# Group averages on VectorE, dense offset products on TensorE, and another order of the first G

**Profiler page.** One profiled execution on the slowest core, in us unless ns is written; L12 is line 12 of the kernel. 1 busy time (PEld: TensorE's weight loads), 2 busy tenths in 40 slices (PEclk: granted clock), 3 DMA queues, 4 the chain that ended last, 5 costly groups with the idle time before them and its releaser, 6 DMA issues.

```text
span 1988.3 us, 29129 instructions
## 1 busy us (share of the span) xinstructions
PE 1977.9 (99%) x10016; PEld 1694.6 (85%) x10016; DVE 1621.5 (82%) x2261; ACT 1003.9 (50%) x1522; POOL 309.3 (16%) x328
## 2 busy tenths in 40 slices
PE   8999999999999999999999999999999999999999
PEld 7888888888888888888888888888888888888887
DVE  7797887978879688796987979788797887969868
ACT  6464454644545455454644546445464454545542
POOL 2030210302102020020201203021020210202001
PEclk8999999999999999999999999999999999999999
DMA  5423425244152431525233342341524315252232
GB/s 201 181 106 118 145 77 198 81 142 158 32 200 84 176 121 53 180 85 200 95 105 131 102 179 100 126 148 58 200 79 155 146 32 200 85 192 104 73 119 75
DMA packets 74203, 250.60 MB, mean 126 GB/s; under 512 B 13184, under 2 KB 14208, under 8 KB 65984
## 3 DMA queue, kind: packets, MB, share of 16 engines
q1 hardware_dynamic: 73488, 248.40, 35.3%
q0 software_dynamic: 688, 1.85, 0.3%
HBM read 209.20 MB, written 40.96 MB: 126 GB/s over the span
## 4 chain that ended last, share of the span: by engine, by line
PE 97%; DMA 1%; DVE 1%; SPq 0%; ACT 0%; POOL 0%; issue 0%; ACTq 0%
PE ps L374 32%; PE ps L375 32%; PE ps L376 32%; DMA pv_lo<-pv_keep 1%; DMA xs_b<-in_x 0%; PE ps L435 0%; DVE bn L259 0%; DMA pv_keep<-tot 0%; SPq L409 0%; ACT xs_a L321 0%; PE ps L287 0%; PE ps L267 0%; ACT xs_b L321 0%; DVE res L340 0%; DVE xs_a L342 0%
## 5 line engine op out<-in xcount | busy, mean ns | idle before, releaser
L374 PE MATMUL ps<-pt_hi,v_hi 128*128 128x512 f32 x1024 | 398.5, 389 | 0.0
L375 PE MATMUL ps<-pt_lo,v_hi 128*128 128x512 f32 x1024 | 398.5, 389 | 0.0
L376 PE MATMUL ps<-pt_hi,v_lo 128*128 128x512 f32 x1024 | 398.3, 389 | 0.0
L374 PE MATMUL ps<-g_hi,h_hi 128*128 128x512 f32 x896 | 348.5, 389 | 0.0
L375 PE MATMUL ps<-g_lo,h_hi 128*128 128x512 f32 x896 | 348.5, 389 | 0.0
L376 PE MATMUL ps<-g_hi,h_lo 128*128 128x512 f32 x896 | 348.5, 389 | 0.0
L374 PE MATMUL ps<-pv_hi,h_hi 128*128 128x256 f32 x896 | 256.1, 286 | 0.1
L375 PE MATMUL ps<-pv_lo,h_hi 128*128 128x256 f32 x896 | 253.6, 283 | 0.0
L376 PE MATMUL ps<-pv_hi,h_lo 128*128 128x256 f32 x896 | 253.5, 283 | 0.0
L1248 POOL PARTITION_ALL_REDUCE tot<-acc x32 | 70.3, 2198 | 1146.1 <-DVE acc L1044 1146.1
L376 PEld LDWEIGHTS ps<-pt_hi,v_lo 128*128 128x128 f32 x1024 | 192.3, 188 | 40.0
(11 more groups left out here) (141 smaller groups left out, 3405.7 us busy)
## 6 DMA issues: line engine op xcount, KB each, us to landing
res<-in_x SPq DMA_DIRECT2D x31, 1024.0 KB, 5.2
pv_hi<-pv_keep SPq DMA_DIRECT2D x16, 1792.0 KB, 7.3
pv_lo<-pv_keep SPq DMA_DIRECT2D x16, 1792.0 KB, 11.2
wm_hi<-wm_keep SPq DMA_DIRECT2D x15, 1792.0 KB, 7.3
wm_lo<-wm_keep SPq DMA_DIRECT2D x15, 1792.0 KB, 11.2
xs_b<-in_x SPq DMA_DIRECT2D x17, 1024.0 KB, 5.0
xs_a<-in_x SPq DMA_DIRECT2D x16, 1024.0 KB, 4.8
ob<-in_x SPq DMA_DIRECT2D x15, 1024.0 KB, 6.9
```

Of the source, the lines that this page charges most:

```text
L374: nc.tensor.matmul(ps[:, bank, cs], lh, rh, start=first, stop=False, skip_group_check=seeded)
L375: nc.tensor.matmul(ps[:, bank, cs], lh, rl, start=False, stop=False, skip_group_check=seeded)
L376: return nc.tensor.matmul(ps[:, bank, cs], ll, rh, start=False, stop=last, skip_group_check=seeded)
```

**Timings so far.**

| | us |
|---|---|
| time, median of 3 (1987.94 to 1991.07) | 1988.79 |
| the profiled execution: own time, span | 1990.04, 1988.3 |
| TensorE busy, VectorE busy, ScalarE busy | 1977.9, 1621.5, 1003.9 |
| TensorE's waits after 60 us that the profile lists | none |
| a 128x512 matmul to the next one, at full and at half clock (first G) | 0.23, 0.43 |
| a 128x256 matmul to the next one (V) | 0.12 |
| granted clock in 30 to 40, 40 to 50, 50 to 60 us | 0.96, 0.52, 1.00 |
| first G: the low half of P5, and of P6, done on VectorE | 38.5, 42.2 |
| first S starts, first V starts on TensorE | 62.98, 101.29 |
| one batch, from V to V on TensorE | 121.3 |

**Task.**

```python
h = _group_norm(x, gn_w, gn_b)                       # x: (16, 512, 32, 32)
qkv = jnp.einsum('bchw,oc->bohw', h, qkv_w) + qkv_b[None, :, None, None]
q, k, v = jnp.split(qkv, 3, axis=1)                  # each to (B, N, C), N = 1024
attn = jax.nn.softmax(jnp.einsum('bnc,bmc->bnm', q, k) / np.sqrt(Cs), axis=-1)
h = jnp.einsum('bnm,bmc->bnc', attn, v)
h = jnp.einsum('bchw,oc->bohw', h, proj_w) + proj_b[None, :, None, None]
return x + h
```

**Modification.** Group averages no longer use TensorE: VectorE transposes the channel sums within blocks of 32, adds groups of 16, spreads the result and transposes back, twice per batch (10 instructions more and 2 evictions less). The offset products become dense: the bias, split in high and low, is broadcast to 128 columns and multiplied with the split weights (12 matmuls of 512 columns each); ScalarE evicts the row, and VectorE takes the columns from it with an identity and a sum. The statistics of batch 0 start when the first half of x is there. In the first G, ScalarE's first seed comes ahead of h's P2 and P6 halves, and VectorE's `g_u4_sum(0)` ahead of P4, P7 and P3. Around the statistics in V, VectorE's order is changed.

```diff
+        def over_groups(dve, b, k, out, scale, offset):
+            nc.vector.transpose(chan_t[:, :], chan[:, :]).then_inc(stat, 1)
+            nc.vector.reduce_sum(gsum[:, :], chan_t[:, :].rearrange("p (g s) -> p g s", s=GS), AX_X).then_inc(stat, 1)
+            nc.vector.tensor_scalar(group_t[:, :].rearrange("p (g s) -> p g s", s=GS),
+                                    gsum[:, :].unsqueeze(2).broadcast_to([P, SQ // GS, GS]),
+                                    scale, offset, ALU.mult, ALU.add).then_inc(stat, 1)
+            nc.vector.transpose(out[:, :], group_t[:, :]).then_inc(stat, 1)
...
-            for j in js:
-                for t in range(CT):
-                    mm = nc.tensor.matmul(ps[:, bank, j:j + 1], w[:, 1, t, j * P:(j + 1) * P],
-                                          vec[:, t:t + 1], start=(t == 0), stop=(t == CT - 1))
+        def offset_product(pe, pair, first, bank):
+            for t in range(CT):
+                left = [v[:, first + t:first + t + 1].broadcast_to([P, P]) for v in (bqkv_hi, bqkv_lo)]
+                mm = product(bank, left, (WS_HI[pair][:, 1, t, :], WS_LO[pair][:, 1, t, :]), t == 0, t == CT - 1)
+            mm.then_inc(vec_mm, 1)
+        def row_to_columns(dve, k, out):
+            nc.vector.tensor_tensor(diag, row, ident[:, :].unsqueeze(1).broadcast_to([P, CT, P]),
+                                    ALU.mult).then_inc(vec_out, 1)
+            nc.vector.reduce_sum(out[:, :], diag, AX_X).then_inc(vec_out, 1)
...
         def pe_setup(pe):
             weight_product(pe, 0)
-            vector_product(pe, raw0, bq, U_BANK, (0, 1))
-            group_mean_mm(pe, 0, NORM_BANK)
-            vector_product(pe, raw0, bq, U_BANK, (2, 3))
-            group_var_mm(pe, 0, NORM_BANK)
+            offset_product(pe, 0, 0, U_BANK)
             weight_product(pe, 1)
...
                 if first and (s, p) == (0, P1):
                     pe.wait_ge(pv_raw, 1)
-                    vector_product(pe, raw1, bv, O_BANK, (0, 1))
-                if first and (s, p) == (0, P5):
-                    vector_product(pe, raw1, bv, O_BANK, (2, 3))
+                    offset_product(pe, 1, 2 * CT, O_BANK)
...
-                    if nxt is not None and (i, p) == (0, P5):
-                        if r == 0:
-                            group_mean_mm(pe, nxt, STAT_BANK)
-                        else:
-                            group_var_mm(pe, nxt, STAT_BANK)
...
             g_seed_u(0)
+            if before is None:
+                h_hi_half(act, b, P2)
+                h_hi_half(act, b, P6)
             g_p5_out(0)
...
             g_u4_sum(0)
+            if before is None:
+                h_lo_half(dve, b, P4)
+                h_s4(dve, b)
+                h_lo_half(dve, b, P7)
+                h_lo_half(dve, b, P3)
...
             g_lo_half(1, P7)
+            if before is None:
+                output_offset(dve)
...
             v_lo_half("c12", 0)
-            running_sum(0, 0)
             v_lo_half("c12", 1)
+            if nxt is not None:
+                group_means(dve, nxt)
+            running_sum(0, 0)
             p_lo_half(0, 0)
+            if nxt is not None:
+                group_variances(dve, nxt)
```

More of the change, by code:

```diff
@@ L97, in group_norm_attention @@
     VPN = len(V_PARTS)
-    V_AT = {p: i + 1 for i, p in enumerate(V_PARTS)}
+    V_HI_AT = {p: i + 1 for i, p in enumerate(V_PARTS)}
+    V_LOWER = sorted(V_PARTS, key=lambda p: p[0] == "low")
+    V_AT = {p: i + 1 for i, p in enumerate(V_LOWER)}
     Q = NT // 2
-    STATS = 2 * CT + 8
+    STATS = 2 * CT + 14
+    SQ = 32
     SUBS = 4
@@ L144, in group_norm_attention @@
         acc, tot = sb("acc", [P, 2, CH]), sb("tot", [P, 2, CH])
-        gavg = sb("gavg", [P, P])
+        ident = sb("ident", [P, P])
+        chan, chan_t, group_t, group = (sb(n, [P, SQ]) for n in ("chan", "chan_t", "group_t", "group"))
+        group_v, gsum = sb("group_v", [P, SQ]), sb("gsum", [P, SQ // GS])
+        gmean, vhalf = group[:, 0:CT], group_v[:, 0:CT]
         gnw, gnb = sb("gnw", [P, CT]), sb("gnb", [P, CT])
         bqkv = sb("bqkv", [P, 3 * CT])
-        bq, bv = bqkv[:, 0:CT], bqkv[:, 2 * CT:3 * CT]
+        bqkv_hi, bqkv_lo = sb("bqkv_hi", [P, 3 * CT], F32R), sb("bqkv_lo", [P, 3 * CT], F32R)
         bp = sb("bp", [P, CT])
@@ L173, in group_norm_attention @@
         wm_kept, pv_kept, wm_in, pv_in = sem("wm_kept"), sem("pv_kept"), sem("wm_in"), sem("pv_in")
[L174 to L175 removed]
+        vec_mm, vec_ev, vec_out = sem("vec_mm"), sem("vec_ev"), sem("vec_out")
+        bqkv_hid, bqkv_lod = sem("bqkv_hid"), sem("bqkv_lod")
+        stat, coef = sem("stat"), sem("coef")
         h_full, h_sum, h_hid, h_lod = sem("h_full"), sem("h_sum"), sem("h_hid"), sem("h_lod")
@@ L252, in channel_stats @@
             if first and part == 0:
-                dve.wait_ge(x_in, 32)
+                dve.wait_ge(x0a_in, 16)
+            if first and part == CT:
+                dve.wait_ge(x0b_in, 16)
             if not first and part == 0:
@@ L259, in channel_stats @@
             nc.vector.bn_stats(bn[:, j, half, :], src).then_inc(stat, 1)
[L261 to L272, removed]
-            dve.wait_ge(stat, at(b, STATS, k + 1))
+        def over_groups(dve, b, k, out, scale, offset):
+            dve.wait_ge(stat, at(b, STATS, k))
+            nc.vector.transpose(chan_t[:, :], chan[:, :]).then_inc(stat, 1)
+            dve.wait_ge(stat, at(b, STATS, k + 1))
+            nc.vector.reduce_sum(gsum[:, :], chan_t[:, :].rearrange("p (g s) -> p g s", s=GS), AX_X).then_inc(stat, 1)
+            dve.wait_ge(stat, at(b, STATS, k + 2))
+            nc.vector.tensor_scalar(group_t[:, :].rearrange("p (g s) -> p g s", s=GS),
+                                    gsum[:, :].unsqueeze(2).broadcast_to([P, SQ // GS, GS]),
+                                    scale, offset, ALU.mult, ALU.add).then_inc(stat, 1)
+            dve.wait_ge(stat, at(b, STATS, k + 3))
+            nc.vector.transpose(out[:, :], group_t[:, :]).then_inc(stat, 1)
@@ L274, in group_deviation, with group_means @@
+        def group_means(dve, b):
+            k = 2 * CT
+            if isinstance(b, int) and b == 0:
+                dve.wait_ge(consts, 2)
+            dve.wait_ge(stat, at(b, STATS, k))
+            nc.vector.reduce_sum(chan[:, 0:CT], bn4[:, :, :, 1], AX_X).then_inc(stat, 1)
+            over_groups(dve, b, k + 1, group, 1.0 / (GS * SUBS), 0.0)
+            k += 5
+            dve.wait_ge(stat, at(b, STATS, k))
             nc.vector.tensor_tensor(dmean[:, :, :], bn4[:, :, :, 1],
-                                    gmean[:, :].unsqueeze(2).broadcast_to([P, CT, SUBS]),
+                                    gmean.unsqueeze(2).broadcast_to([P, CT, SUBS]),
@@ L292, in rsqrt_seed, with group_variances @@
+            nc.vector.reduce_sum(chan[:, 0:CT], dvar[:, :, :], AX_X).then_inc(stat, 1)
+        def group_variances(dve, b):
+            over_groups(dve, b, STATS - 5, group_v, 0.5 / (GS * SUBS), 0.5 * EPS)
             dve.wait_ge(stat, at(b, STATS, STATS - 1))
-            nc.vector.tensor_scalar(rstd[:, :].bitcast(I32), vhalf[:, :].bitcast(I32), -0.5,
+            nc.vector.tensor_scalar(rstd[:, :].bitcast(I32), vhalf.bitcast(I32), -0.5,
                                     float(0x5F3759DF - 0x400000), ALU.mult, ALU.add).then_inc(stat, 1)
@@ L355, in output_offset, with scores_offset @@
         def output_offset(dve):
-            dve.wait_ge(vec_mm, 2)
-            nc.vector.tensor_tensor(obias[:, :], ps[:, O_BANK, 0:CT], bp[:, :], ALU.add).then_inc(vec_out, 1)
+            row_to_columns(dve, 1, obias)
+            dve.wait_ge(small_in, 4 * 16)
+            nc.vector.tensor_tensor(obias[:, :], obias[:, :], bp[:, :], ALU.add).then_inc(vec_out, 1)
+            dve.wait_ge(vec_out, 6)
+        def scores_offset(dve):
+            row_to_columns(dve, 0, gbias)
+            nc.vector.tensor_tensor(tbias[:, :], gbias[:, 2:4], gbias[:, 0:2], ALU.subtract).then_inc(vec_out, 1)
         H_LATE = H_ORDER[-2:]
@@ L421, in weight_product @@
                     if pair == 1 and t == 0 and j == U_BANK - CT:
-                        pe.wait_ge(vec_out, 1)
-                    if pair == 1 and t == 0 and j == NORM_BANK - CT:
-                        pe.wait_ge(stat, STATS - 1)
+                        pe.wait_ge(vec_ev, 1)
                     js = slice(j * P, (j + 1) * P)
@@ L429, in weight_product @@
                         mm.then_inc(wp_mm, 1)
-        def vector_product(pe, w, vec, bank, js):
-            for j in js:
-                for t in range(CT):
-                    mm = nc.tensor.matmul(ps[:, bank, j:j + 1], w[:, 1, t, j * P:(j + 1) * P],
-                                          vec[:, t:t + 1], start=(t == 0), stop=(t == CT - 1))
-            if CT - 1 in js:
-                mm.then_inc(vec_mm, 1)
+        def offset_product(pe, pair, first, bank):
[4 more added lines that the diff above has]
+        def row_to_columns(dve, k, out):
+            dve.wait_ge(vec_ev, k + 1)
```

(97 more changed lines are left out.)

27 lines of the change are left out of this document (10 added, 17 removed).

**Predicted.** TensorE was taken to bound the kernel, unless a feeder then binds. Group averages 6.6 us, plus setup and first G 4.8, less 0.5 for the output offset, gave 10.9 us, so 1977.9 us, range 1973.5 to 1984.0.

**After the run.** The kernel needs nearly the same time, 0.19% less.

| | before | after |
|---|---|---|
| time, median of 19 runs each, us | 1988.87 (1986.98 to 1992.46) | 1985.51 (1983.98 to 1986.86) |
| ratio after to before | | 0.9981, 95% interval 0.9974 to 0.9987 |
| span of the profiled execution, us | 1988.3 | 1983.6 |
| one batch, V to V, us | 121.27 | 120.82 |
| first S starts, first V starts on TensorE, us | 62.98, 101.29 | 63.59, 102.69 |

The account below looks back on a forecast made before the run.

Parts of the forecast that it names:

- a gain of 4.3 us: Setup and first G, up to the first V: 4.8 us gained, less 0.5 us for VectorE's added output offset.
- 0.22 us for each of 30 group averages, 6.6 us: In V, 15 batches: each group average takes 0.34 us where one matmul takes 0.12; removing 30 gains 6.6 us.
- the way to 1997 us: Strongest contrary case: VectorE's longer statistics block costs TensorE 1 us per batch, setup's gain lost; slower had chance 0.04.
- the dense product in the setup: Setup: twelve matmuls, 2.7 us, replace 18.03 to 22.77, giving 2.0 us, plus 1.4 us if the clock stays full.
- the 3 us of waits that the forecast held: First G: VectorE's chain of h binds, so TensorE waits some 3 us in all.
- VectorE's low half of P6 ready near 40.3 us: First G: with statistics some 2 us earlier, this half is ready near 40.3 us, 42.2 before.
- the first G ends at 58.2 us: First G's end: 56.6 at full clock, near 61 with the former half clock; 58.2 taken against 62.98, gaining 4.8 us.
- VectorE's output offset delays the first V by 0.5 us: Start of the first V: it hangs on sums in S, and VectorE's added output offset delays it about 0.5 us.
- The 3.3 us for the second one-column group: First G before the change: the one-column group from 40.72 takes 3.3 us, against 2.7 us dense.

**Why the prediction was wrong.**

**The main cause.** The group averages in V gave what was forecast, 6.7 us, and the rest of the change took back 3 us or so ahead of the first V, where a gain of 4.3 us was forecast, by VectorE's and ScalarE's queues. VectorE works in the first G almost without a break on the halves of h, and what is placed ahead of the last of them (P3) delays the first S by as much: S starts 12.5 us behind P3's low half, in three variants whose P3 is done at 47.0, 48.4 and 49.1 us. The change put the offset's columns (1.6 us) and the early U4 sum ahead of it: it is done at 50.2, 7.8 us behind P6's half, where it was 5.0 us with neither and 6.4 us with the columns alone. Behind P3's half ScalarE's queue holds a seed that TensorE needs, which made a wait of 3.0 us, with half clock after it in the profiled execution. With the one-column offset products and the old order of the first G put back, and the group averages by transposes, VectorE's order in V and the early statistics kept, the kernel took 1981.14 us at a ratio of 0.9960 to the kernel before (0.9946 to 0.9973), against 0.9981 (0.9974 to 0.9987) of the full change. A second trial gave 1982.16 us at 0.9967, with an interval (0.9955 to 0.9979) that overlaps that of the full change.

**Right: 0.22 us for each of 30 group averages, 6.6 us.** V to V fell from 121.27 to 120.82 us. From the first V to the end, all nine traces of kernels with the new averages take 1880.9 to 1881.3 us, against 1887.0 before. The longer block of short instructions on VectorE made TensorE wait nowhere in the loop, and the way to 1997 us, which needed that, did not come. One wait of 0.3 us is new in the last batch.

**Right, but for where it began: the dense product in the setup.** It takes 2.8 us (19.16 to 21.94) where 4.7 were, and the clock stays at full. The second weight product ended at 33.0, 2.0 us earlier than before and not 3.4 (31.7) as forecast, mainly because the first weight product, with more of it at half clock in this execution, ended 1.2 us later. And an earlier end is only as good as what waits for it: TensorE then stood for 0.9 us at P1 and 2.0 us at P6. These are the 3 us of waits that the forecast held, but by luck: the product before ended 1.3 us later than thought, and P6's half came 2.1 us later.

**Wrong: VectorE's low half of P6 ready near 40.3 us.** It was ready at 42.4, against 42.2 before. The statistics did end 1.9 us earlier (18.0 for 19.9), but the short instructions behind them, nine of them and then five, took 5.5 us, where the eight of the kernel before, with TensorE's two averages between them, took 3.4 us (19.95 to 23.31). In VectorE's timeline after:

```profile
18.59 0.19 DVE L273 TENSOR_REDUCE gsum<-chan_t 128x2 f32<-128x32 f32 x1
18.81 0.73 DVE L275 TENSOR_SCALAR group_t<-gsum 128x32 f32<-128x32 f32 x1
19.57 0.21 DVE L279 STREAM_TRANSPOSE group<-group_t 128x32 f32<-128x32 f32 x1
19.82 0.97 DVE L291 TENSOR_TENSOR dmean<-bn,group 128x16 f32<-128x16 f32 x1
20.82 1.22 DVE L295 TENSOR_TENSOR dsq<-dmean 128x16 f32<-128x16 f32 x1
...
22.96 0.18 DVE L275 TENSOR_SCALAR group_t<-gsum 128x32 f32<-128x32 f32 x1
```

GpSimd makes four low halves, 1.3 us each, from 16.95 to 22.0. Within that time a subtraction of 16 columns takes 0.97 us and a product 1.22 us; the like take 0.17 us in V. With the statistics cut to a quarter of the columns VectorE was 1.4 us earlier at their end and no earlier at the chain's, 23.5 us, and the time stayed (ratio 0.9982). The trace of before had shown it, and I had not asked why:

```profile
20.85 0.70 DVE L274 TENSOR_TENSOR dmean<-bn,gmean 128x16 f32<-128x16 f32 x1
21.59 0.17 DVE L278 TENSOR_TENSOR dsq<-dmean 128x16 f32<-128x16 f32 x1
```

The Trainium skill, GPSIMD Engine Reference, section 1. Specifications, says that GpSimd shares its memory interfaces with VectorE and that contention comes with VectorE instructions that have two inputs there or run in a two-port mode; the trace agrees, as the stretched ones read two tensors or are a `tensor_scalar`, while the sums (0.19 us) and transposes (0.21 us) between them are not stretched.

**Wrong: the first G ends at 58.2 us.** It ended at 63.6, 5.4 us later. The P6 product started at 42.5 and not 40.3 (2.2 us). From there on the sum took it that TensorE binds, with 1.6 us for half clock; the half clock cost about 1.4 us (by my estimate from the starts), but a wait of 3.0 us for ScalarE stands in no term of the sum. I had not followed ScalarE's queue. In it the seed of U of the second half stands behind P3's half of h and three halves of V's operands; TensorE wanted it at 49.4 us and had it at 52.5. With this seed and that of Y moved ahead of P3's half, the wait and the half clock went, and S started 3.6 us earlier (59.95); with the seed of Y alone moved, the wait stayed at 2.5 us. In the kernel before TensorE was behind and never met this order.

The Trainium skill, PSUM — Partial Sum Buffer, section Engine vs sequencer instructions, says that the queues of ScalarE and VectorE are strictly first in, first out; the trace agrees: ScalarE idled 3.8 us, until 47.9, ahead of P3's half, with the seed of Y behind it, whose source had been ready since 44.9, and that of U, whose source had been ready since 46.9.

**Right here: VectorE's output offset delays the first V by 0.5 us.** Its 1.6 us stand ahead of a sum that S needs. In the full change the gaps between S's first matmuls are 0.8 us in all (none before), and 0.4 us with the column blocks cut to 16 elements. The price is larger where S starts earlier: with the old order of the first G 1.4 us against 0.4 us, and with both seeds moved one wait of 2 us.

**Wrong: a stretch at half clock read as a price.** The 3.3 us for the second one-column group, and the half clock behind it, were read from one execution. In an execution of the one-column kernel at full clock it takes 1.84 us. Before, 19 executions ran from 1986.98 to 1992.46, and the profiled one, 1990.04, is 1.2 us over their median: part of what was to be gained was, by this, not there in a median run. The full change's 19 times span 2.9 us, those of before 5.5 us.

**Left open.** How much of the 3 us is the new order's alone: with the old order the ratio was 0.9969 (0.9957 to 0.9981) against 0.9981 (0.9974 to 0.9987), which the intervals do not part; the traces, one execution each, say 1.3 us. Nor do the times part what the dense products cost: with the old order and the one-column products 0.9960 and 0.9967, with the old order and the dense ones 0.9969. GpSimd's low halves were not moved away from the statistics, so that the early start's worth without them is not known.

**What to carry to other kernels.**

When the bottleneck engine gets faster in one stretch, follow its next needs through the queues of the others, entry by entry: the instruction that it waits for may be ready long since and stand behind one that is not. Work taken from the bound engine and given to one that is not bound over the whole run can still be lost, if in that stage the other engine is the one without a gap: here 12 matmuls looked cheaper than 32 one-column ones, and with their columns on VectorE they saved nothing that the times show. And a price read from a stretch at half clock should be checked against the spread of the times before it is counted as a gain.

**What the runs showed of the hardware.**

- Short VectorE instructions beside GpSimd's 128x512 subtractions (1.3 us each, four in a row) took 0.7 to 1.2 us in the place of 0.17 or 0.18 us, when they read two tensors or were a `tensor_scalar`; reductions and 32x32 transposes in the same stretch took 0.17 to 0.21 us. In the full change the three stretched ones ended at 19.54, 20.79 and 22.04 us. If GpSimd's four, from 16.95 to 22.01, are evenly spaced (an estimate), the second ends near 19.5, the third near 20.8 and the last at 22.0: each stretched one ended with an instruction of GpSimd. In the run with short columns and the new order a `tensor_scalar` that began at 18.43, where by the same estimate one GpSimd instruction gave way to the next, took 0.18 us.
- A group average as a two-instruction float32 matmul of 4 columns took 0.22 us of TensorE's stream at full clock, nearly that of two matmuls of 256 columns (0.12 us each).
- The same code met half clock at different lengths from execution to execution: the first weight product had six matmuls at 0.43 us before full clock in one trace and twelve in another, which moved its end from 18.0 to 19.2 us. The Trainium skill, TensorE: Matmul & The Clock Gate, section What's actually happening, says that this count varies from run to run of one kernel; the traces agree. Here it cost nothing that shows in the dense kernel, since the chain of h, which starts from the input's transfer, comes later.
